# The input side of an eight-core FFN-attention-FFN kernel: row layout of x, split parameters, the first two layer norms, and the order of turning chunks

## The diff under test

- A partition now holds two neighbouring tokens of a sequence, so x comes in, and the result goes out, in rows of 1 KB and not in two of 512 B.
- `bo` and `wo` leave `params` (633 KB before) for a tensor `late`, which is sent last; `params` goes second in the queue, behind the first chunk of x.
- The norm of the first FFN phase and the one before attention take (var + eps)^-0.5 from two GpSimd instructions instead of ScalarE's Sqrt and VectorE's reciprocal; ScalarE loads no Sqrt table there. The first norm goes chunk by chunk, not half by half.
- In the first phase the chunks are turned one per step. The context network comes one step later.
- The guard's squares and flag leave VectorE's queue ahead of the first update for places behind updates 1 and 3.
- The keep-warm matmuls at the start (18 in a row) become 6, and 2 each behind the landing of x chunk 0, x chunk 1 and params; others are added in the first steps and in the drain, and 8 ahead of the opening become 4, 20 ahead of the output 17.

```diff
-WARM_START, WARM_CYCLE, WARM_OPENING, WARM_OUTPUT, WARM_NORM = 18, 4, 8, 20, 22
+WARM_COLD, WARM_X, WARM_CYCLE, WARM_DRAIN, WARM_OPENING, WARM_OUTPUT, WARM_NORM = 6, 2, 4, 1, 4, 17, 22
...
+    def power(self, pool, first, last):
+        pool.wait_ge(self.moments_ready, last * ST)
+        self.nc.gpsimd.tensor_scalar(self.std[:, t], self.moments[:, t, 1], LN_EPS, None,
+                                     ALU.add).then_inc(self.std_ready, last - first)
+        pool.wait_ge(self.std_ready, last)
+        self.nc.gpsimd.tensor_tensor(self.rstd[:, t], self.std[:, t],
+                                     self.s.minus_half[:].to_broadcast([P, (last - first) * ST]),
+                                     ALU.pow).then_inc(self.rstd_ready, last - first)
...
+        context_at = 2 if inputs else 1
...
-                x_tiles = inputs["x"].rearrange("b (u p) f -> p (b u) f", p=P)
+                x_tiles = inputs["x"].rearrange("b (p u) f -> p b (u f)", p=P)
                 for k in range(CHUNKS):
-                    sp.dma_start(x_of(k), x_tiles[:, k * ST:(k + 1) * ST, :]).then_inc(x_loaded[k], 16)
-                sp.dma_start(p[:], inputs["params"]).then_inc(params_loaded, 16)
+                    sp.dma_start(x_of(k).rearrange("p u f -> p (u f)"), x_tiles[:, k]).then_inc(x_loaded[k], 16)
+                    if k == 0:
+                        sp.dma_start(p[:], inputs["params"]).then_inc(params_loaded, 16)
                 sp.dma_start(guard.early[:], inputs["early"]).then_inc(guard.early_loaded, 16)
                 sp.dma_start(s.groups[:], inputs["groups"]).then_inc(s.groups_loaded, 16)
+                sp.dma_start(s.late[:], inputs["late"]).then_inc(s.late_loaded, 16)
...
-                pe.wait_ge(opening.rows_set, 1 + HPG)
-                keep_warm(nc, s, psum[:, L3, :], WARM_START)
-                pe.wait_ge(params_loaded, 16)
+                pe.wait_ge(warm_set, 1)
+                for loaded, n in ((None, WARM_COLD), (x_loaded[0], WARM_X), (x_loaded[1], WARM_X), (params_loaded, WARM_X)):
+                    if loaded:
+                        pe.wait_ge(loaded, 16)
+                    keep_warm(nc, s, psum[:, L3, :], n)
             turn(0)
-            turn(1)
+            if not inputs:
+                turn(1)
...
+                if t == STEPS:
+                    if guard:
+                        pe.wait_ge(guard.step, 7)
+                    pe.wait_ge(g_act, 3)
                 if 0 <= t - 3:
+                    if t >= STEPS and opening:
+                        keep_warm(nc, s, psum[:, CONTEXT, :], WARM_DRAIN)
                     layer4(t - 3)
...
+                if t < CHUNKS - 1 and inputs:
+                    keep_warm(nc, s, psum[:, L4, :], CHUNKS - 1 - t)
+                    turn(t + 1)
+                elif t < CHUNKS - 1:
+                    keep_warm(nc, s, psum[:, L4, :], 1)
+                if t in (context_at, context_at + 1):
+                    context_layer(t - context_at)
...
-                nc.scalar.activation(table_call[:, 0:1], s.eps[:], ACT.Sqrt)
-                for f in range(2):
-                    norm.root(act, f * CHUNKS // 2, (f + 1) * CHUNKS // 2)
                 nc.scalar.activation(table_call[:, 1:2], s.eps[:], ACT.Gelu)
-                act.wait_ge(params_loaded, 16)
-                act.wait_ge(consts_ready, 5)
...
             if opening:
-                nc.scalar.activation(table_call[:, 0:1], s.eps[:], ACT.Sqrt)
-                next_norm.root(act, 0, CHUNKS // 2)
                 put(STEPS, False)
                 put(STEPS + 1, False)
-                next_norm.root(act, CHUNKS // 2, CHUNKS)
...
                 for k in range(CHUNKS):
                     dve.wait_ge(x_loaded[k], 16)
                     norm.statistics(dve, k)
-                    if k >= CHUNKS - 2:
-                        norm.half(dve, k - (CHUNKS - 2))
+                    if k != 1:
+                        norm_chunk(max(k - 1, 0))
...
+                norm_chunk(CHUNKS - 1)
                 guard.angles(dve)
-                guard.squares(dve)
-                guard.flag(dve)
-                s.vector_flag = read_flag(dve, s)
...
                     cycle(u)
+                    if guard and u == 1:
+                        guard.squares(dve)
+                    if guard and u == CHUNKS - 1:
+                        guard.flag(dve)
+                        s.vector_flag = read_flag(dve, s)
```

More of the change, by code:

```diff
@@ L71 @@
 EARLY, EARLY_COLS = _columns(_EARLY_WIDTHS)
+LATE, LATE_COLS = _columns(_LATE_WIDTHS)
 COPIES = 4
@@ L88, in col @@
 def col(params, name, k=0, n=None):
-    a, w = COL[name] if name in COL else EARLY[name]
+    a, w = [table[name] for table in (COL, EARLY, LATE) if name in table][0]
     return params[:, a + k:a + k + (w if n is None else n)]
@@ L252, in root, with reciprocals @@
                                   bias=self.s.eps[:]).then_inc(self.std_ready, last - first)
-    def factors(self, dve, first, last):
+    def reciprocals(self, dve, first, last):
         t = slice(first * ST, last * ST)
@@ L258, in factors, with shifts @@
         self.nc.vector.reciprocal(self.rstd[:, t], self.std[:, t]).then_inc(self.rstd_ready, last - first)
+    def power(self, pool, first, last):
+        t = slice(first * ST, last * ST)
+        pool.wait_ge(self.moments_ready, last * ST)
[5 more added lines that the diff above has]
+                                     ALU.pow).then_inc(self.rstd_ready, last - first)
+    def shifts(self, dve, first, last):
+        t = slice(first * ST, last * ST)
         dve.wait_ge(self.rstd_ready, last)
@@ L280, in half @@
         first, last = f * CHUNKS // 2, (f + 1) * CHUNKS // 2
-        self.factors(dve, first, last)
+        self.shifts(dve, first, last)
         for k in range(first, last):
@@ L318, in zeros @@
         s, nc, done = self.s, self.nc, self.zeros_set
+        nc.gpsimd.memset(s.minus_half[:], -0.5).then_inc(done, 1)
         nc.gpsimd.memset(s.peak[:], 0.0).then_inc(done, 1)
         nc.gpsimd.memset(s.v_next[:], 0.0).then_inc(done, 1)
-        pool.wait_ge(done, 2)
+        pool.wait_ge(done, 3)
         for j in range(HPG):
@@ L324, in zeros @@
             nc.gpsimd.memset(s.v_next[:, :, :, j, at:at + 1], 1.0).then_inc(done, 1)
-    ZEROS = 2 + HPG
+    ZEROS = 3 + HPG
     def max_rows(self, dve):
@@ L433, in keep_warm @@
 def keep_warm(nc, s, bank, n):
-    ones = s.max_row[:].rearrange("p (o f) -> p o f", o=1).to_broadcast([P, BANK // P, P])
+    ones = s.ones[:].rearrange("p (o f) -> p o f", o=1).to_broadcast([P, BANK // P, P])
     for _ in range(n):
-        nc.tensor.matmul(bank, s.max_row[:], ones, start=True, stop=True)
+        nc.tensor.matmul(bank, s.ones[:], ones, start=True, stop=True)
 def natural_scores(nc, s, banks, h, b):
@@ L516, in ffn_phase @@
         next_norm = Norm(nc, ctx, s, tag + "_next").into(next_normed, rows_ready, pool_ready) if opening_follows else None
-        guard = Guard(nc, ctx, s, psum[:, L4]) if inputs else None
+        guard = Guard(nc, ctx, s, psum[:, CONTEXT]) if inputs else None
         opening = Opening(nc, ctx, s, psum, ft_ready) if opening_follows else None
@@ L532, in sync @@
             if inputs:
-                x_tiles = inputs["x"].rearrange("b (u p) f -> p (b u) f", p=P)
+                x_tiles = inputs["x"].rearrange("b (p u) f -> p b (u f)", p=P)
                 for k in range(CHUNKS):
-                    sp.dma_start(x_of(k), x_tiles[:, k * ST:(k + 1) * ST, :]).then_inc(x_loaded[k], 16)
-                sp.dma_start(p[:], inputs["params"]).then_inc(params_loaded, 16)
+                    sp.dma_start(x_of(k).rearrange("p u f -> p (u f)"), x_tiles[:, k]).then_inc(x_loaded[k], 16)
+                    if k == 0:
+                        sp.dma_start(p[:], inputs["params"]).then_inc(params_loaded, 16)
                 sp.dma_start(guard.early[:], inputs["early"]).then_inc(guard.early_loaded, 16)
                 sp.dma_start(s.groups[:], inputs["groups"]).then_inc(s.groups_loaded, 16)
-                for loaded in x_loaded + [params_loaded, guard.early_loaded, s.groups_loaded]:
+                sp.dma_start(s.late[:], inputs["late"]).then_inc(s.late_loaded, 16)
+                for loaded in x_loaded + [params_loaded, guard.early_loaded, s.groups_loaded, s.late_loaded]:
                     sp.wait_ge(loaded, 16)
             if out is not None:
-                out_tiles = out.rearrange("b (u p) f -> p (b u) f", p=P)
+                out_tiles = out.rearrange("b (p u) f -> p b (u f)", p=P)
                 for k in range(CHUNKS):
                     sp.wait_ge(x_ready, k + 1)
-                    sp.dma_start(out_tiles[:, k * ST:(k + 1) * ST, :], x_of(k)).then_inc(stored, 16)
+                    sp.dma_start(out_tiles[:, k], x_of(k).rearrange("p u f -> p (u f)")).then_inc(stored, 16)
                 sp.wait_ge(stored, 16 * CHUNKS)
@@ L551, in gpsimd @@
             for k in range(CHUNKS):
+                if inputs:
```

(81 more changed lines are left out.)

13 lines of the change are left out of this document (8 added, 5 removed).

## The program it belongs to

```python
def _layernorm(x):                      # over the last axis, eps 1e-5
    return (x - mean) / sqrt(var + eps)

def ffn(x):                             # x: 256 x 128 per sequence, weights 128->128->64->32->1
    gf = sigmoid(gelu(gelu(x.mean(1) @ gw1 + gb1) @ gw2 + gb2) @ gw3 + gb3)   # one per sequence
    out = x
    for _ in range(3):
        tf = sigmoid(gelu(gelu(gelu(out @ w1 + b1) @ w2 + b2) @ w3 + b3) @ w4 + b4)  # one per token
        coupling = 0.1 + adaptive_range * (0.7 * gf + 0.3 * tf - 0.5) * 2.0
        out = out + coupling * twist(out)        # twist: the four quarters of a row reordered, two negated
    return out

x = x + 0.5 * ffn(layernorm(x))
x = x + attention(layernorm(x))         # 16 heads of 8, softmax(scores) @ V for 16 channel scales, summed
x = x + 0.5 * ffn(layernorm(x))         # x: 32 x 256 x 128, f32
```

## Where the time went without the edit

| | |
|---|---|
| three runs | 537.42, 538.84, 549.5 us; median 538.84 |
| profiled execution | 545.29 us; span 543.5 us on core 7, the slowest |
| spans of cores 0 to 6 | 534.9, 537.7, 536.3, 535.1, 535.6, 534.1, 534.3 us |
| mean granted TensorE clock | 0.970 to 0.977 on cores 0 to 6, 0.958 on core 7 |
| ScalarE / VectorE / TensorE busy (core 7) | 90% / 88% / 76% of the span |
| largest group | L1201 ScalarE exp, 235 x 1896 ns = 423.2 us of ScalarE's 486.8 us |
| chain that ended last | ScalarE 57%, issue 18%, TensorE 15%, DMA 2% |
| input transfers, to landing | x 4 x 128 KB, 4.2 us; params 633 KB, 9.1 us; early 392 KB, 9.6 us; groups 656 KB, 10.7 us |

### One profiled run, no edit

How to read it: one execution, slowest core, us unless ns; L and a number is a source line. 1 busy time by engine, 2 the same in 40 slices (tenths; PEclk the granted TensorE clock), 3 DMA queues, 4 the chain that set the end, 5 groups by cost and what they waited for, 6 DMA issues and landing times.

```text
span 543.5 us, 8380 instructions; the slowest of 8 cores (534.1 to 543.5 us)
## 1 busy us (share of the span) xinstructions
PE 414.5 (76%) x3342; PEld 163.5 (30%) x3342; DVE 478.4 (88%) x627; ACT 486.8 (90%) x402; POOL 10.0 (2%) x23
## 2 busy tenths in 40 slices
PE   5998968976767789677777987767766666676996
PEld 3555533422222224122222232222221111122653
DVE  4457589899999999999999999999999899996456
ACT  3475579999999999999999999999999999997475
POOL 3000200000000000000000000000000000000100
PEclk9587769999999999999999999999999999999998
DMA  6000000000000000000000000000000000000001
GB/s 163 3 2 1 0 2 0 1 1 2 0 1 1 2 0 1 1 1 1 1 1 0 1 2 1 0 2 1 0 1 1 1 1 1 1 1 1 2 1 39
DMA packets 2647, 3.31 MB, mean 6 GB/s; under 512 B 176, under 2 KB 2224, under 8 KB 2608
## 3 DMA queue, kind: packets, MB, share of 16 engines
q1 hardware_dynamic: 2608, 2.77, 2.0%
HBM read 2.25 MB, written 0.52 MB: 5 GB/s over the span
## 4 chain that ended last, share of the span: by engine, by line
ACT 57%; issue 18%; PE 15%; ACTq 6%; DVE 2%; DMA 2%; SPq 0%; DVEq 0%
ACT ex L1201 55%; ACTq L1189 6%; PE ffn_psum_a L585 2%; DMA params<-in_params_dram 2%; PE ffn_psum_a L350 1%; PE ffn_psum_a L437 1%; PE ffn_psum_c L585 1%; PE ffn_psum_a L594 1%; PE ffn_psum_a L566 1%; PE att_psum L437 1%; PE ffn_psum_c L594 1%; PE ffn_psum_a L604 1%; PE ffn_psum_a L616 1%; PE ffn_psum_c L604 1%; PE ffn_psum_c L616 1%
## 5 line engine op out<-in xcount | busy, mean ns | idle before, releaser
L1201 ACT ACTIVATE ex<-st 128x2048 f32<-128x2048 f32 x235 | 423.2, 1896 | 0.2 <-issue 0.2
L1298 PE MATMUL att_psum<-ex,v_now 128*32 128x512 f32 x2048 | 245.1, 601 | 107.6 <-ACT ex L1201 107.2
L1298 PEld LDWEIGHTS att_psum<-ex,v_now 128*32 128x32 f32 x2048 | 54.1, 109 | 254.3 <-ACT ex L1201 174.2
L1429 DVE STREAM_TRANSPOSE turned<-att_psum 128x512 f32<-128x512 f32 x64 | 44.8, 705 | 5.0 <-PE att_psum L1298 3.7
L1410 DVE SCALAR_TENSOR_TENSOR frac<-frac,bits 128x2048 f32<-128x2048 f32 x21 | 48.0, 2288 | 0.4
L1417 DVE SCALAR_TENSOR_TENSOR ex<-ex,frac 128x2048 f32<-128x2048 f32 x21 | 48.0, 2288 | 0.3
L1406 DVE SCALAR_TENSOR_TENSOR ex<-frac 128x2048 f32<-128x2048 f32 x21 | 47.5, 2260 | 0.1
L1356 DVE TENSOR_REDUCE peak<-att_psum 128x4 f32<-128x1024 f32 x28 | 33.3, 1215 | 0.2 <-PE att_psum L445 0.2
L1370 DVE COPY st<-att_psum 128x1024 f32<-128x1024 f32 x28 | 33.1, 1216 | 0.0
L1398 DVE TENSOR_SCALAR bits<-st,chan_bits 128x2048 uint32<-128x2048 f32 x21 | 26.7, 1271 | 0.9
L1402 DVE TENSOR_SCALAR frac<-bits 128x2048 uint32<-128x2048 uint32 x21 | 25.8, 1227 | 0.7
(11 more groups left out here) (199 smaller groups left out, 415.4 us busy)
## 6 DMA issues: line engine op xcount, KB each, us to landing
groups<-in_groups_dram SPq DMA_DIRECT2D x1, 656.0 KB, 10.7
params<-in_params_dram SPq DMA_DIRECT2D x1, 633.0 KB, 9.1
x<-in_x_dram SPq DMA_DIRECT2D x4, 128.0 KB, 4.2
out_dram<-x SPq DMA_DIRECT2D x4, 128.0 KB, 1.8
early<-in_early_dram SPq DMA_DIRECT2D x1, 392.0 KB, 9.6
```

Of the source, the lines that this page charges most:

```text
L1201: nc.scalar.activation(ex[:, slot].rearrange("p b k q -> p (b k q)"), st[:, pair, c % HPP].rearrange("p b q -> p (b q)"), ACT.Exp, scale=s ...
L1298: ins = nc.tensor.matmul(psum[STRIP * b:STRIP * (b + 1), bank, :], v_now[:, b, kc, h * HPP + jj, :], ex[:, slots[0]:slots[1] + 1:slots[1] ...
L1429: nc.vector.transpose(turned[:, 2 * (g % 4):2 * (g % 4) + 2].rearrange("p w c s -> p (w c s)"), psum[:, PV + g % 4, :]).then_inc(pv_used, 1)
```

## Forecast, written ahead of the run

ScalarE's exps bind from 65 us on, so only the first 65 us can give time. Gains of 1.0 + 2.5 + 0.5 = 4.0 us of 538.8, plus perhaps 1 us from the clock, gave 534.0 us, range 529.5 to 539.0.

## Measured

New time over old: 1.0217, so slower.

| | before | after |
|---|---|---|
| times, median (all) | 539.66 us (537.42, 538.84, 540.49, 549.5) | 551.43 us (551.13, 551.33, 551.54, 553.0) |
| ratio, 95% interval | | 1.0217 [1.0186, 1.0248] |
| profiled execution, time and span | 545.29, 543.5 us | 551.13, 549.3 us |
| spans of its 8 cores | 534.1 to 543.5 us | 540.6 to 549.3 us |
| mean granted clock | 0.958 to 0.977 | 0.936 to 0.964 |

The change made the kernel slower by 2.2% (1.9 to 2.5%). The time is that of the slowest of 8 cores, so it also hangs on how many cores are hit by what follows; the single cores tell more.

A forecast was written before the change was run, and what follows sets the result against it.

The forecast's parts named there:

- The start: First chunk's copy to ft, 10.68 us before, put near 7.3 us: 3.4 us earlier, 3 us kept at fourth layer-1 Gelu.
- The first update: Fourth to next layer-1 Gelu: 0.9 us charged for base's wait, 1.2 us for the later flag; about 1 us gain left.
- The opening: Table load at 40.76 us leaves: 2.5 us less, if GpSimd's power is ready before drain ends, two instructions below 1 us.
- Output and stores: Output and stores at the kernel's end: 0.5 us of gain.
- The sum: Whole kernel: 1.0 + 2.5 + 0.5 = 4.0 us of gain, of 538.8 us.
- The clock: Core 7's early clock loss after idling for params should become rarer, adding perhaps 1 us to the median's gain.
- The strongest rival: At start, TensorE waits for x, clock falls to 0.5 on some core in most runs: 543 us, still within 2%.

## Review

### Why the prediction was wrong

The main cause of the measured outcome: TensorE's clock. The change took the kernel from 539.66 to 551.43 us because it opened three thin places in TensorE's work in the first 35 us, and behind them the clock fell from 2.4 to 1.2 GHz on all eight cores of the profiled execution by 35 us, where one core of eight had fallen by then before the change. At half clock a step of the FFN pipeline took 3.48 us instead of 2.02 us, and the first exp of attention, from which all cores need the same 469 to 472 us to the end before and after, started at 72 to 80 us instead of 63 to 66 us (74.5 us on the one slow core of before). With the same changed kernel and keep-warm matmuls put into the three places, no core fell before 43.9 us, the median core went from 543.55 to 535.45 us (535.6 us before the change) and the time to 539.36 us.

Point by point:

- *The start, 3.4 us earlier at the first copy, 3 us kept at the fourth layer-1 Gelu.* Right where the clock was up: the first copy to `ft` moved from 10.5 to 11.4 us to 7.7 to 8.0 us on four cores, and the fourth Gelu from 19.60 to 16.44 us on core 0; with the gaps filled it was 2.92 us earlier on core 5. Three cores (3, 4, 5) were still cold there: eight keep-warm matmuls with a wait for x behind them did not bring them up, four more took 2.07 instead of 1.19 us, and their fourth Gelu came at 18.65 to 19.57 us, within 0.7 us of before. With 18 in a row at the start all eight cores were at full clock by 7.0 us.
- *The first update, 0.9 us for the context network a step later; 1.2 us for the flag between updates.* The signs were right and the second size too small. With the clock held the first cost 1.17 us, the guard's sums 0.43 us and the flag 1.68 us (a step of 3.70 instead of 2.02 us): VectorE is held by its seven instructions and then by 1.03 us in which the flag is read into a register. Together these 3.28 us took the whole 2.92 us of the start.
- *The opening, 2.5 us, if power on GpSimd is ready before the drain ends and its two instructions stay below 1 us.* Neither came out. From the last Tanh to the copy of the first turned chunks core 5 took 2.84 instead of 4.37 us, but before it was at half clock from 41.2 us; core 4, whose clock held there before, took 3.69 us, so 0.85 us is the change's. The power of the first half ran at 41.06 to 42.23 us, behind the last Tanh (40.83 us). On the second half GpSimd needed 1.99 us from the moments to the shift where the root and the reciprocal had needed 1.08 us, and the lead was gone (47.69 against 47.61 us at the next turning).
- *Output and stores, 0.5 us.* Nothing of it is seen: from the first exp to the end the cores took 469 to 472 us before and after.
- *The sum, 4 us.* Core 5 with the gaps filled ended 2.5 us earlier than before, in part because its clock fell less often in the opening. Beside core 4 of before, whose clock held up to 56.4 us, the first exp came 0.62 us earlier. So the sum was too large by more than 3 us even with the clock held, by the terms of the flag, the opening and the output.
- *The clock: "the change should make this rarer".* This is the step that failed. The prediction knew the mechanism from the one slow core of before, which idled 3.65 us and ran at 0.53 for 18 us, and asked only whether the params would come too late. It did not go through the new order of TensorE's work to see where it is thin. The two places that mattered are elsewhere. From the fourth turning to the first update the context network now has steps with little else in them: with only the start mended TensorE was busy 4.3 to 4.5 of the 6 us from 14 to 20 us on three cores, where it had been busy 5.3 us before the change. Five of eight cores fell there, at 19.2 to 20.7 us; with this place filled too (5.4 to 5.8 us busy), none did. And behind the flag TensorE waits 1.60 us: with only this gap open all eight cores fell, at 29.0 to 32.4 us, the median core took 540.75 us and the kernel 548.13 us; with it filled 535.45 and 539.36 us. The flag's stall was in the prediction, priced as 1.2 us of VectorE's time; its real price was the clock behind it, 5.3 us on the median core and 8.8 us on the time.
- *The strongest rival, 543 us, by a fall at the start on some core.* The right kind, at a third of the size: it took a fall as one core's misfortune that costs 8 us less a gain of 4 us. After the change every core fell, on core 0 from 18.2 to 69.4 us, and the slowest of eight makes the time.

The Trainium skill says of the mechanism, in its page "TensorE: Matmul & The Clock Gate", section "Part 1: The HAM clock gate (the "warmup" mystery)": "the default state is throttled, and activity releases the throttle". The cold keep-warm matmuls at the start and the clock that filled gaps hold up agree with it; core 0 after the change does not, which was busy 12.00 of 12.00 us from 30 to 42 us and stayed at half clock for 51 us in all, and here the measurement decides. In the section "HAM oscillation — how this bites in real kernels" it describes a wait between groups of matmuls that throttles the engine, so that the group behind it starts cold; here a wait for VectorE of 1.60 us did that on all eight cores.

The kernel before was near this edge itself: on the two chips of the experiments it had one to three cores at 544 us or more, with mean clocks of 0.952 or less, in ten of 14 executions. The filled kernel had none in four, and its slowest core took 538.3 us.

What stays open: how much each gap takes of the 12 us by itself is known for the flag's alone; the start and the first update were closed one after the other and not each by itself. Putting back orders of the old kernel showed little, since the old order with the new chunk-by-chunk norms leaves TensorE waiting (the time was 551.45 us with the old turning order, 555.38 us with the old guard place and start too). Why a core of the kernel before idled 1.93 us for the params at 8.9 us and kept its clock to 41 us, while 1.60 us behind the flag was too much, is not shown either; the work around the two waits differs. And why one core comes back to full clock after 3 to 7 us and another after 50 us was not found.

### What to carry to other kernels

When a change reorders the engine ahead of a tuned, clock-sensitive stretch, price each new wait of TensorE twice: as time, and as the clock of what follows, at the slower step that the same trace shows (here 3.48 for 2.02 us). Moving 2 us of VectorE's work from a place where keep-warm matmuls cover it to one where nothing does can cost more than the work. Read what the change gains by itself between cores that held their clock in both kernels. Where the metric is the slowest core, look at every core's clock, and test a suspected gap by filling it, not by putting an old order back.

### What the runs showed of the hardware

- In this place a wait of 1.60 us was enough: with only the flag's gap open TensorE had been at 1.00 for 24 to 27 us and fell on eight of eight cores, between 0.8 us ahead of the wait's end and 2.3 us behind it. Four matmuls of 0.30 us each in that wait kept it up on all eight. The length of the wait alone does not decide: before the change core 0 waited 1.93 us for the params, at 8.9 to 10.8 us, and held 1.00 up to 41.0 us.
- Being busy did not bring the clock back soon. Core 0 after the change was busy 12.00 of 12.00 us between 30 and 42 us and stayed at 0.50 for 51 us in all.
- The granted clock of a window reads 1.00 from the start of the program, also where it is not so: on core 4 after the change the window from 5 to 12 us says 1.00, and the pair of layer-1 matmuls in it took 1.22 instead of 0.70 us. Until the clock's record begins (13.2 us there), the durations have to be read.
- GpSimd's power took 0.72 us for two columns and 1.04 to 1.17 us for four, so by these sizes some 0.3 to 0.4 us of it do not depend on the columns (an estimate from the two). Its two instructions, VectorE's shift and GpSimd's part of the normalising set a beat of about 1.8 us per chunk: for the third and fourth chunk GpSimd goes from one to the next without a wait for x, so its own chain and not the transfers sets when they can be turned.
